# Rotary rows swapped by transfers between partitions instead of by two projections, in a fused retention and mixture-of-experts kernel

### What is the reference?

```python
def _rotate_every_two(x):
    x1 = x[..., ::2]
    x2 = x[..., 1::2]
    return jnp.stack((-x2, x1), axis=-1).reshape(x.shape)
...
q = (x @ Wq + bq).reshape(B, S, H, key_dim).transpose(0, 2, 1, 3)
k = ((x @ Wk + bk) * scaling).reshape(B, S, H, key_dim).transpose(0, 2, 1, 3)
...
qr = q * cos + _rotate_every_two(q) * sin
kr = k * cos + _rotate_every_two(k) * sin
...
qk = jnp.einsum('bhsd,bhtd->bhst', qr, kr) * mask
```

### Which lines change?

The projections `rks` and `rqs` and their weights are gone. ScalarE adds the bias to `rk` (slot 8) and to `rq` (slot 16) into `rot`, then two DMAs of SyncE's queue copy the even rows to the odd ones of the neighbouring part of `rot` and the odd rows to the even ones. GpSimd multiplies both key parts by the tables and adds them in slot 10; VectorE multiplies both query parts in slot 18, reading SBUF, and GpSimd adds them in slot 19 instead of 18. The projection `rq` stands in slot 16 where `rks` stood, and slot 17 holds no projection. ScalarE's high part of the query moves from slot 18 to 19.

```diff
-    front = [("aq", 0), ("ak", 1), ("rks", 0), ("rq", 1), ("rqs", 0), ("kT", 1)]
+    front = [("aq", 0), ("ak", 1), ("rq", 0), ("kT", 1)]
...
+            def swap_rows(b, use, n):
+
+                sp.wait_ge(*bank_read(use, b - 1))
+                for t in range(2):
+                    sp.dma_start(rot[t:P:2, n + 1, :], rot[1 - t:P:2, n, :]).then_inc(swapped[use].sem, 16)
...
                 if A:
                     slot_rotary(i, 2)
+                if ahead:
+                    swap_rows(i + 1, "rk", 2)
+                if A:
                     slot_maxima(i, 1)
...
                 if ahead:
                     spill_qk(i + 1)
+                    swap_rows(i + 1, "rq", 0)
                 if A:
                     slot_maxima(i, 3)
...
             spill_qk(0, first=True)
+            swap_rows(0, "rk", 2)
+            swap_rows(0, "rq", 0)
             sp.wait_ge(spilled_a.sem, 96)
...
-                    if ahead and s == 17:
-                        project(i + 1, "rq", w_rq, xnT)
-                        project(i + 1, "rqs", w_rqs, xnT)
...
                     if ahead and s == 16:
-                        project(i + 1, "rks", w_rks, xnT)
+                        project(i + 1, "rq", w_rq, xnT)
...
-            def rotary_term(b, n):
-
-                use, tab = (("rq", cos_q), ("rqs", sin_q), ("rk", cos_k), ("rks", sin_k))[n]
-                if n in (0, 3):
-                    v.wait_ge(*qk_done.before(b))
-                v.wait_ge(*bank_full(use, b - 1))
-                v.scalar_tensor_tensor(rot[:, n, :], bankof(use), colb[:, n:n + 1], tab[:], ALU.add,
-                                       ALU.mult).then_inc(*read(use))
+            def query_turned(b):
+
+                v.wait_ge(*swapped["rq"].count(b, 32))
+                for n, tab in ((0, cos_q), (1, sin_q)):
+                    v.tensor_tensor(rot[:, n, :], rot[:, n, :], tab[:], ALU.mult).then_inc(qc_done.sem, 1)
...
-                    if ahead and s == 17:
-                        rotary_term(i + 1, 0)
-                        rotary_term(i + 1, 1)
...
-                    if ahead and s == 16:
-                        rotary_term(i + 1, 3)
+                    if ahead and s == 18:
+                        query_turned(i + 1)
...
+            def query_biased(b):
+
+                a.wait_ge(*bank_full("rq", b - 1))
+                a.activation(rot[:, 0, :], bankof("rq"), ACT.Identity, bias=colb[:, 0:1]).then_inc(*read("rq"))
...
+                    if ahead and s == 16:
+                        query_biased(i + 1)
                     if ahead and s == 17:
                         key_high(i + 1)
-                    if ahead and s == 18:
+                    if ahead and s == 19:
                         query_high(i + 1)
...
-            def key_cosine(b):
-
-                p.wait_ge(*bank_read("rk", b - 1))
-                p.tensor_tensor(rot[:, 2, :], rot[:, 2, :], cos_k[:], ALU.mult).then_inc(kc_done.sem, 1)
+            def key_turned(b):
+
+                p.wait_ge(*swapped["rk"].count(b, 32))
+                for n, tab in ((2, cos_k), (3, sin_k)):
+                    p.tensor_tensor(rot[:, n, :], rot[:, n, :], tab[:], ALU.mult).then_inc(kc_done.sem, 1)
...
                     if ahead and s == 10:
-                        key_cosine(i + 1)
-                    if ahead and s == 17:
+                        key_turned(i + 1)
                         key_sum(i + 1)
                     if has_weight:
                         weight(units, unit)
                     if ahead and s == 18:
-                        query_sum(i + 1)
                         key_low(i + 1)
                     if ahead and s == 19:
+                        query_sum(i + 1)
                         query_low(i + 1)
```

More of the change, by code:

```diff
@@ L219, in build @@
         iota = sb("iota", [P, NT, E])
-        w_rq, w_rqs, w_rk, w_rks = (sb(n, [P, D]) for n in ("w_rq", "w_rqs", "w_rk", "w_rks"))
+        w_rq, w_rk = (sb(n, [P, D]) for n in ("w_rq", "w_rk"))
         w_vg = sb("w_vg", [P, 4 * D])
@@ L317, in build @@
         qk_done = sig("rotary_sums_done", 2)
-        kc_done = sig("key_cosine_done", 1)
+        swapped = {n: sig(f"rotary_rows_swapped_{n}", 32) for n in ("rk", "rq")}
+        kc_done, qc_done = sig("key_turned", 2), sig("query_turned", 2)
         rhi_done, rlo_done = sig("rotary_high_done", 2), sig("rotary_low_done", 2)
@@ L382, in iterations @@
             iteration(B + 1, False, False, True)
-        n_loads = {loaded: 0, late_loaded: 0, split_ld: 0, loaded_act: 11}
+        n_loads = {loaded: 0, late_loaded: 0, split_ld: 0, loaded_act: 10}
         flat = "p i n -> p (i n)"
@@ L400, in _ @@
             ld(ident[:], tabs["ident"])
-            for dst, name in ((colb, "columns"), (w_aq, "wq"), (w_ak, "wk"), (w_rk, "Wk"), (w_rks, "Wk_swapped")):
+            for dst, name in ((colb, "columns"), (w_aq, "wq"), (w_ak, "wk"), (w_rk, "Wk")):
                 ld(dst[:], ins[name])
@@ L877, in _ @@
             transposed_scaled(0)
-            for use, w, source in (("aq", w_aq, hT), ("ak", w_ak, hT), ("rk", w_rk, xnT), ("rks", w_rks, xnT),
-                                   ("rq", w_rq, xnT), ("rqs", w_rqs, xnT)):
+            for use, w, source in (("aq", w_aq, hT), ("ak", w_ak, hT), ("rk", w_rk, xnT), ("rq", w_rq, xnT)):
                 if use == "rq":
@@ L1220, in _ @@
             low_parts(0)
-            for n in (3, 0, 1):
-                rotary_term(0, n)
+            query_turned(0)
             keys_copy(0)
@@ L1470, in iteration @@
                         key_biased(i + 1)
+                    if ahead and s == 16:
+                        query_biased(i + 1)
                     if ahead and s == 17:
                         key_high(i + 1)
-                    if ahead and s == 18:
+                    if ahead and s == 19:
                         query_high(i + 1)
-            for dst, name in ((w_rq, "Wq"), (w_rqs, "Wq_swapped")):
-                ld(dst[:], ins[name])
+            ld(w_rq[:], ins["Wq"])
             for dst, name in ((cos_q, "cos_q"), (sin_q, "sin_q")):
@@ L1493, in _ @@
             key_biased(0)
+            query_biased(0)
             key_high(0)
@@ L1526, in norms @@
                 p.tensor_tensor(lnc[:, 8, :], lnc[:, 6, :], lnc[:, 5, :], ALU.mult).then_inc(lnf.sem, 1)
-            def key_cosine(b):
-                p.wait_ge(*bank_read("rk", b - 1))
-                p.tensor_tensor(rot[:, 2, :], rot[:, 2, :], cos_k[:], ALU.mult).then_inc(kc_done.sem, 1)
+            def key_turned(b):
+                p.wait_ge(*swapped["rk"].count(b, 32))
+                for n, tab in ((2, cos_k), (3, sin_k)):
+                    p.tensor_tensor(rot[:, n, :], rot[:, n, :], tab[:], ALU.mult).then_inc(kc_done.sem, 1)
             def key_sum(b):
-                p.wait_ge(*kc_done.count(b, 1))
-                p.wait_ge(*bank_read("rks", b - 1))
+                p.wait_ge(*kc_done.count(b, 2))
                 p.tensor_tensor(rot[:, 2, :], rot[:, 2, :], rot[:, 3, :], ALU.add).then_inc(qk_done.sem, 1)
             def query_sum(b):
-                p.wait_ge(*bank_read("rq", b - 1))
-                p.wait_ge(*bank_read("rqs", b - 1))
+                p.wait_ge(*qc_done.count(b, 2))
                 p.tensor_tensor(qd[:, b % 2, :], rot[:, 0, :], rot[:, 1, :], ALU.add).then_inc(qk_done.sem, 1)
@@ L1668, in _ @@
             p.wait_ge(loaded.sem, 16 * n_loads[loaded])
-            key_cosine(0)
+            key_turned(0)
             key_sum(0)
```

### What did one profiled run look like?

How to read it: one execution, slowest core, us unless ns; L and a number is a source line. 1 busy time by engine, 2 the same in 40 slices (tenths; PEclk the granted TensorE clock), 3 DMA queues, 4 the chain that set the end, 5 groups by cost and what they waited for, 6 DMA issues and landing times.

```text
span 2065.8 us, 36684 instructions
## 1 busy us (share of the span) xinstructions
PE 1971.3 (95%) x13408; PEld 1098.2 (53%) x13408; DVE 1572.4 (76%) x2786; ACT 1014.9 (49%) x1639; POOL 881.7 (43%) x888
## 2 busy tenths in 40 slices
PE   5888999999999999999999999999999999999997
PEld 2435555555555555555555555555555555555544
DVE  5648788786877868688786868878687887868745
ACT  2345545454454555445555554545545454544542
POOL 3131534435354452625435263443626354342445
PEclk7579999999999999999999999999999999999999
DMA  7121231414223141322314132141413314141101
GB/s 228 41 86 53 85 99 44 144 49 123 62 78 102 54 144 48 108 77 67 113 49 142 40 115 85 56 125 43 142 43 95 97 42 144 44 126 49 51 25 62
DMA packets 127043, 174.53 MB, mean 84 GB/s; under 512 B 21520, under 2 KB 50960, under 8 KB 126864
## 3 DMA queue, kind: packets, MB, share of 16 engines
q1 hardware_dynamic: 106848, 137.23, 22.0%
q10 hardware_dynamic: 20016, 34.95, 5.7%
HBM read 107.87 MB, written 64.23 MB: 83 GB/s over the span
## 4 chain that ended last, share of the span: by engine, by line
PE 85%; DVE 6%; issue 4%; ACT 3%; SPq 1%; POOL 1%; DMA 1%; POOLq 0%; ACTq 0%; DVEq 0%
PE psum L556 79%; PE psum L562 4%; DVE mx L1015 2%; PE psum L718 2%; DVE rsc L976 2%; ACT arena L1324 1%; DVE hid L1113 1%; SPq L392 1%; ACT hid L1397 1%; ACT Os L1328 0%; POOL hid L1618 0%; DMA d_ak<-ak_hi 0%; DVE ctxt L1040 0%; DVE rec L1038 0%; SPq L428 0%
## 5 line engine op out<-in xcount | busy, mean ns | idle before, releaser
L1324 ACT ACTIVATE arena<-psum 128x1024 f32<-128x1024 f32 x512 | 524.6, 1025 | 458.5 <-PE psum L556 457.5
L1015 DVE TENSOR_REDUCE mx<-psum 128x2 f32<-128x1024 f32 x512 | 624.9, 1221 | 115.3 <-PE psum L556 110.0
L1618 POOL TENSOR_TENSOR hid<-hid,wbc 128x512 f32<-128x512 f32 x256 | 334.7, 1310 | 499.8 <-DVE hid L1119 476.1
L1113 DVE SCALAR_TENSOR_TENSOR hid<-hid,psum 128x512 f32<-128x512 f32 x288 | 197.2, 685 | 173.4 <-ACT hid L1397 173.4
L556 PE MATMUL psum<-hid,w_down 128*128 128x512 f32 x576 | 298.7, 601 | 2.9 <-POOL hid L1618 2.6
L1570 POOL TENSOR_TENSOR gn<-gn,neghalf 128x16 f32<-128x16 f32 x64 | 185.9, 2905 | 240.2 <-DVE gn L1000 240.2
L556 PE MATMUL psum<-arena,vt 128*26 128x512 f32 x2048 | 276.8, 613 | 7.0 <-ACT arena L1324 7.0
L556 PE MATMUL psum<-akp,aqp 24*128 24x512 f32 x1024 | 267.4, 513 | 9.7 <-DMA akp<-d_ak 9.7
L556 PE MATMUL psum<-aqp,akp 26*128 26x512 f32 x1024 | 260.8, 505 | 11.1 <-ACT arena L1324 10.7
L556 PEld LDWEIGHTS psum<-aqp,akp 26*128 26x128 f32 x1024 | 96.4, 185 | 275.0 <-issue 162.2
L1119 DVE TENSOR_TENSOR hid<-hid,psum 128x512 f32<-128x512 f32 x288 | 195.7, 680 | 18.5 <-PE psum L556 18.2
(11 more groups left out here) (182 smaller groups left out, 2950.0 us busy)
## 6 DMA issues: line engine op xcount, KB each, us to landing
wbc<-d_w ACTq DMA_DIRECT2D x128, 256.0 KB, 3.4
aqp<-d_aq SPq DMA_DIRECT2D x256, 48.0 KB
akp<-d_ak SPq DMA_DIRECT2D x256, 48.0 KB
d_rk<-rot SPq DMA_DIRECT2D x48, 256.0 KB, 3.9
d_rq<-rot SPq DMA_DIRECT2D x48, 256.0 KB, 4.0
rqp<-d_rq SPq DMA_DIRECT2D x256, 48.0 KB
rkp<-d_rk SPq DMA_DIRECT2D x256, 48.0 KB
d_aq<-aq_hi SPq DMA_DIRECT2D x32, 256.0 KB, 3.0
```

Source lines behind the costliest of these rows:

```text
L1015: v.tensor_reduce(mx[:, i, h:h + 2], pair(use, b), AX_X, ALU.max).then_inc(*read(use, b))
L1113: v.scalar_tensor_tensor(t, t, 1.0, bankof(f"ga{u}", b), ALU.add, ALU.mult).then_inc(*read(f"ga{u}", b))
L1324: a.activation(PT[:, k:k + 2, :], pair(use), ACT.Exp).then_inc(*read(use))
L1618: p.tensor_tensor(t, t, wbc[:, e % WB, :], ALU.mult).then_inc(hidw.sem, 1)
```

### How long did it take before?

| | |
|---|---|
| time, median of 3 runs | 2068.8 us (2067.35 to 2073.42) |
| the profiled execution's own time | 2067.6 us |
| its span | 2065.8 us |
| TensorE busy | 1971.3 us (95%) |
| VectorE busy | 1572.4 us (76%) |
| ScalarE busy | 1014.9 us (49%) |
| GpSimd busy | 881.7 us (43%) |
| mean granted TensorE clock | 0.973 |
| chain that ended last | TensorE 85%, VectorE 6%, issue 4%, ScalarE 3% |

### What was predicted before the run?

The prediction took TensorE to bound the kernel where the change acts. It summed -9.5 us (slot 17), +2 (start) and +1.5 (stretched neighbours) to -6, giving 2063 us, 0.3% less, range 2050 to 2070.

### What happened to the run time?

Change in run time: +0.66%.

The change makes the kernel slower: 2085.1 us (2070.2 to 2091.9) against 2069.4 us (2066.5 to 2081.0) of before, ratio 1.0066 with a 95% interval of 1.0051 to 1.0080. The profiled execution took 2083.3 us with a span of 2081.2, 15.4 us more than the span of before.

A forecast was written before the change was run, and what follows sets the result against it.

The forecast's parts named there:

- What slot 17 gains while the clock holds: Slot 17, gate to up: shrinks by only about 0.63 us, not 1.72; about 9.5 us gained over 15 iterations.
- The floor: Gate to up in slot 18, 2.57 us, taken as the pace of the tanh and product chain limiting slot 17.
- That idle time of TensorE costs nothing more: Slot 17: the other 1.1 us an iteration only become TensorE idle time, with no further cost counted.
- The start: Key's transfer (some 4 us) and two more GpSimd products before transposition: vt's memset and first scores about 2 us later.
- 1 to 2 us for stretched neighbours in slots 10 and 18: GpSimd's extra product in slot 10 and VectorE's SBUF products in slot 18 may stretch neighbours, 1 to 2 us in all.
- the later stores: Later stores of the query: over 10 us of room before slot 4, so no cost was counted.
- The strongest way to the other side: GpSimd's wait in slot 19 or VectorE's in slot 18 loses 1 us an iteration net, about 2076 us; slower 0.13.

### Why was the prediction wrong?

The prediction said 2063 us, 0.3% less, with 2050 to 2070 as the range; the kernel took 2085.1 us, 0.66% more by the ratio. The main cause is TensorE's clock: behind the hole in slot 17 it fell to its lower level in twelve of fourteen iterations, 7.24 us for a stretch that takes 5.66 us where it holds. The steps:

**What slot 17 gains while the clock holds: right, in part by luck.** It said that without its two projections slot 17 would not shrink by 1.72 us but by about 0.63 us, since the up product waits for ScalarE's tanh and VectorE's product on the gate. In the two slots where the clock held, gate to gate took 5.65 us instead of 6.39, 0.73 us less, with TensorE waiting 0.28 us for ScalarE and 0.55 us for VectorE. The floor was read from slot 18, 2.57 us from gate to up, as the length of that chain; but there TensorE's products stand back to back without a wait, so it was the length of the products. The chain's own length, 2.45 us, showed only in the changed kernel, and lies close to it by chance.

**That idle time of TensorE costs nothing more: wrong, and the main cause.** The prediction let 1.1 us an iteration "become TensorE idle time" and stopped there. In twelve of fourteen iterations the granted clock fell to the 1.2 GHz level for about 3.4 us right behind that hole (stretches of 3.4 us: 2.57 us busy at a clock of 0.95, then 0.55, then 1.00), and the same eight products with vt took 1.69 to 1.93 us instead of 1.06. Such a slot takes 7.24 us: 0.73 us gained became 0.85 us lost, twelve times, 10.2 us lost against 1.5 us gained in the other two. Three runs bind this to the hole. The kernel before, with only the two projections of slot 17 cut to 32 columns and no swap by transfers at all, took 7.23 to 7.27 us in 13 of 14 slots of its profiled execution, and left 960 columns of TensorE's work per iteration out for a ratio of 0.9982 (0.9957 to 1.0008), that is for nothing. The changed kernel with one useless projection of 0.86 us back in slot 17 had no drop in 14 slots and took 2068.9 us, a ratio of 0.9989 to the kernel before, which took 2073.4 us beside it; the change alone had 1.0066, so putting work back took 0.8% off. The changed kernel with its real query projection moved from slot 16 to slot 17 had none either, 121.0 us an iteration instead of 122.8, and took 2064.1 us beside 2069.2, a ratio of 0.9969.

The Trainium skill, "TensorE: Matmul & The Clock Gate", Part 1, says that a monitor grants the clock by how busy TensorE has lately been, with the low level as the default state, and that its phase is not tied to the program. This trace agrees with the two levels (1.00, and 0.55 as the mean of a stretch that is nearly all at the lower one), and a phase of its own fits what it shows, that a hole of the same 0.28 and 0.55 us was followed by a drop in twelve iterations and by none in two; no run here shows the monitor's phase itself. The Trainium skill, on that page in its section "HAM oscillation — how this bites in real kernels", tells of a kernel that pays the transition once in every step of its loop because a wait recurs there. Here it was paid twelve times, and the recurring wait was for other engines, not for a DMA; the waits of that kernel are longer than its compute, and here 0.28 and 0.55 us in a loop that is otherwise full were enough.

**The start: right in kind, sized too small.** The prediction allowed 2 us, for a key that goes through a transfer of some 4 us and two GpSimd products more before its transposition. From ScalarE's biased key to GpSimd's first product it took 8.8 us, as the transfers stood behind spills in SyncE's queue, and of the two GpSimd products the kernel before has one as well. The key transposes came 10 us later and the first scores 3.4 us (37.71 instead of 34.28 us). With the memset of vt moved out of that chain they came at 35.95 us: about half of the 3.4 us was the memset, and the rest is VectorE's copy of the transposed keys at the end of the chain. The prediction missed a second term: GpSimd's subtractions on the expert weights also came later and fell upon a VectorE product of two SBUF tensors, 4.91 instead of 0.50 us, for which TensorE waited 4.31 us. By slot 16 of iteration 1 the kernel was 8.4 us behind in this trace, and 11.2 us in that of the kernel with the useless projection, whose start is the same. With that projection in place, the memsets moved ahead and the subtractions moved to slot 4, the product took 0.50 us again and the time fell from 2068.9 to 2065.1 us. So about 4 us of the start's loss are accounted for by experiment. How much of the rest is the clock, which goes up and down in iterations 0 and 1 of every kernel, stays open: filling slot 17 of iteration 0 as well did not bring it back (ratio to the kernel before 0.9964, where without it 0.9952 was measured).

The Trainium skill, "SBUF — State Buffer", section "SBUF: two separate sides", has GpSimd and VectorE share a pair of ports that one instruction locks whole, a VectorE operation with two SBUF inputs included. The trace agrees: the product began at 48.25 us under a GpSimd subtraction of 4.04 us, and ended at 53.16 us, 0.3 us behind the end of the next one.

**1 to 2 us for stretched neighbours in slots 10 and 18: too much.** VectorE's second query product in slot 18 does stretch beside GpSimd (1.78 us, where the first takes 0.69). But in iterations without a drop the whole iteration took 121.2 to 121.3 us instead of 122.0, all of it slot 17's 0.73 us, so the key products in slot 10, the query products in slot 18 and the later stores cost TensorE nothing.

**The strongest way to the other side** was named as GpSimd's late high part or the swapped rows behind the spills, 2076 us. The rows were there: the last two transfers were issued at 1844.8 us, and VectorE's product at 1856.8 us did not wait. GpSimd did wait 1.3 us for ScalarE's high part in slot 19, but the iterations in which the clock held lost nothing by it. Slower it was, by the clock.

### What carries over to other kernels?

Before taking work off an engine that is busy all the time, look at what it does in the freed time: if the next instruction waits for another engine, the slot keeps the length of that chain and the rest becomes a hole. On TensorE price such a hole twice, as time not gained and as a possible stretch at half clock behind it, times the iterations; here a hole of 0.83 us in two pieces cost 1.6 us more wherever the clock fell behind it. Then try the remaining work in the hole before giving the change up: the same products with one projection a slot later turned 0.66% slower into 0.31% faster.

### What did the runs show of the hardware?

- TensorE's granted clock fell behind two waits of 0.28 and 0.55 us with 0.66 us of products between them, in a loop that is otherwise full. It fell as well behind a single wait of 0.54 us with four products of 32 columns ahead of it, in 13 of 14 iterations of the kernel before with its two projections cut. It did not fall behind one wait of 0.73 us in the slot before, in any of 14 iterations. So the length of the wait alone does not decide. Whether it is the place of the hole or the small products around it was not tried.
- The same hole is not always followed by a drop: 12 of 14 in the changed kernel, 13 of 14 in the kernel before with the hole. In iterations 1 to 8 of the changed kernel the slots came 122.82 us apart and the falls 122.88, so that the fall moved from 2.65 us behind the slot's gate to 3.08 us; in the two slots after that there was none. Times of one kernel over its executions follow the mean clock, 2070.2 us at 0.967 to 2091.9 us at 0.956 for the changed one.
- A VectorE product of two SBUF tensors waited through two GpSimd instructions in a row (4.04 and 1.32 us), not only through the one it met.
- A DMA of 64 rows of 2 KB between neighbouring partitions took 3.5 us in the median from issue to landing (1.9 to 5.4); the query's two, issued at 1844.8 us, were not needed before VectorE's product at 1856.8 us.
